# Block 0 of a differential-attention and MoE kernel: four heads of scores at a time, from two row groups

**Trace summary.** How to read it: one execution, slowest core, us unless ns; L and a number is a source line. 1 busy time by engine, 2 the same in 40 slices (tenths; PEclk the granted TensorE clock), 3 DMA queues, 4 the chain that set the end, 5 groups by cost and what they waited for, 6 DMA issues and landing times.

```text
span 208.3 us, 5454 instructions; the slowest of 8 cores (205.1 to 208.3 us)
## 1 busy us (share of the span) xinstructions
PE 183.2 (88%) x1400; PEld 139.2 (67%) x1400; DVE 160.2 (77%) x447; ACT 133.6 (64%) x444; POOL 102.7 (49%) x199
## 2 busy tenths in 40 slices
PE   6998999999669889899899799899797789999980
PEld 2453455557338678777678568678596679999980
DVE  4295637898877997798979989889996627869762
ACT  4269237988765557799998796997998132232210
POOL 7242000386384665574888887838885101222101
PEclk9996555555955979999999999999999799999996
DMA  4855339999930000000000000000000000000000
GB/s 110 269 138 143 88 104 176 295 129 159 259 55 0 0 5 0 2 5 0 3 3 3 0 0 17 3 0 3 0 3 3 13 3 0 3 2 2 3 13 13
DMA packets 14602, 10.55 MB, mean 51 GB/s; under 512 B 1068, under 2 KB 14444, under 8 KB 14572
## 3 DMA queue, kind: packets, MB, share of 16 engines
q1 hardware_dynamic: 14156, 10.07, 20.8%
q10 hardware_dynamic: 416, 0.14, 0.3%
HBM read 8.76 MB, written 1.44 MB: 49 GB/s over the span
## 4 chain that ended last, share of the span: by engine, by line
PE 56%; issue 14%; DVE 12%; POOL 10%; ACT 6%; POOLq 1%; DVEq 1%; ACTq 0%
PE H L987 10%; PE S L924 6%; PE S L930 6%; PE S L987 5%; PE XB L1007 5%; PE OB L1031 4%; ACT ex L550 3%; PE S L933 3%; PE OB L1053 3%; DVE nm L703 3%; POOL rz L491 3%; PE H L887 3%; PE S L1053 2%; PE YB L1053 2%; POOL yacc L515 2%
## 5 line engine op out<-in xcount | busy, mean ns | idle before, releaser
L550 ACT ACTIVATE ex<-S,nm 128x128 f32<-128x128 f32 (+3 forms) x128 | 67.2, 547 | 15.6 <-DVE nm L703 15.5
L703 DVE TENSOR_REDUCE nm<-S 128x1 f32<-128x384 f32 (+3 forms) x88 | 54.6, 634 | 13.3 <-PE S L933 13.0
L491 POOL TENSOR_TENSOR rz<-Z,minus_one 128x1 f32<-128x1 f32 x48 | 27.6, 575 | 30.0 <-ACT ex L550 29.8
L930 PE MATMUL S<-k_stack,q_stack 72*128 72x256 bf16 (+2 forms) x96 | 32.3, 375 | 8.7 <-ACT ex L550 8.1
L581 ACT COPY xT<-XB 128x512 f32<-128x512 f32 (+2 forms) x45 | 23.8, 529 | 11.1 <-PE XB L1007 11.0
L987 PE MATMUL H<-n2T,w1s 128*128 128x128 f32 x160 | 27.5, 297 | 3.0 <-DVE gact L843 2.5
L1007 PE MATMUL XB<-ident,ex 128*128 128x128 f32 x148 | 28.0, 309 | 1.0 <-DVE ex L823 0.7
L550 ACT ACTIVATION_READ_ACCUMULATOR ex<-S,nm 128x1 f32 x128 | 28.7, 224 | 0.0
L566 ACT ACTIVATE th<-H 128x256 f32<-128x256 f32 x40 | 15.8, 395 | 17.1 <-PE H L987 14.3
L987 PEld LDWEIGHTS H<-n2T,w1s 128*128 128x128 f32 x160 | 22.3, 202 | 6.5 <-issue 4.6
L823 DVE SCALAR_TENSOR_TENSOR ex<-ex,negc 128x128 f32<-128x128 f32 (+3 forms) x49 | 25.7, 537 | 1.0 <-POOL negc L492 0.4
(11 more groups left out here) (151 smaller groups left out, 298.7 us busy)
## 6 DMA issues: line engine op xcount, KB each, us to landing
k_stack<-k_parts SPq DMA_DIRECT2D x18, 96.0 KB
w1s<-w SPq DMA_DIRECT2D x1, 1408.0 KB, 9.1
w3s<-w SPq DMA_DIRECT2D x1, 1408.0 KB, 7.7
w2s<-w_full SPq DMA_DIRECT2D x1, 1024.0 KB, 8.3
q_stack<-q_parts SPq DMA_DIRECT2D x9, 96.0 KB
k_parts<-parts SPq DMA_DIRECT2D x6, 128.0 KB, 2.3
k_stack<-k_parts SPq DMA_DIRECT2D x12, 48.0 KB
q_parts<-parts SPq DMA_DIRECT2D x3, 128.0 KB, 2.3
```

Of the source, the lines that this page charges most:

```text
L491: then_wait(gp.tensor_tensor(rz[:, i:i + 1], Z[:, zb, 1, h:h + 1], minus_one[:, :], ALU.pow))
L550: ins = nc.scalar.activation(ex[:, u % EXR, m, 0:N], S[f % RING][:, c * N:(c + 1) * N], ACT.Exp, bias=nm[:, u % NMR, m:m + 1], scale=1.0, ...
L703: v.tensor_reduce(dst, src, AX.X, ALU.max, negate=True).then_inc(nm_ready, 1)
L930: mm(sbank[:, c * N:(c + 1) * N], stacks[0][:, h, j * P:(j + 1) * P], stacks[1 + m][:, h, 0:N], start=(c == 0), stop=False, skip_group_che ...
```

**Starting point.**

| | us |
|---|---|
| median of 2 runs | 211.35 (208.88 to 213.83) |
| profiled execution, its own time | 209.9 |
| its span, slowest of 8 cores (205.1 to 208.3) | 208.3 |
| TensorE busy (matmuls) | 183.2 |
| VectorE busy | 160.2 |
| ScalarE busy | 133.6 |
| GpSimd busy | 102.7 |

**Reference program.**

```
# per core: x is 512 x 128, 16 heads of width 8, 8 experts of width 352, shared expert of width 192
n1 = layernorm(x)
q, k1, k2, v = (n1 @ W.T for W in (Wq, Wk1, Wk2, Wv))     # split in 16 heads
s1, s2 = q @ k1.T * 8**-0.5, q @ k2.T * 8**-0.5           # causal mask
attn = softmax(s1) - sigmoid(lambda_logit) * softmax(s2)
attn = attn / max(sum(|attn|), 1e-6)
x1 = x + layernorm((attn @ v) @ Wo.T)
n2 = layernorm(x1)
comb = top 2 of softmax(n2 @ gate_w.T), else 0
y = sum_e comb[e] * (silu(n2 @ w1[e]) * (n2 @ w3[e])) @ w2[e] + swiglu_shared(n2)
out = x1 + layernorm(y)
```

**Change tried.** In block 0 the heads are taken in the order 0, 1, 4, 5, 2, 3, 6, 7, 8, 9, 12, 13, ... Two fills (four heads) are made together: the products go by turns to the one and the other bank, from two groups of 32 rows, and two mask products follow. The pairs of fills are made at ticks 0, 1, 5 and 9. The value projection is issued behind the first four heads of scores, and the three VectorE steps on lambda behind the first maxima. The other hunks carry the new order of heads to the sums and to the value products.

```diff
--- before.py
+++ after.py
@@ -200,7 +200,17 @@
     fill_of = {reg: f for f, (_, regs) in enumerate(fills) for reg in regs}
 
 
-    made_at = [min(t0, fills[f - RING][0] + (2 * span(t0) <= 512)) if f >= RING else min(f, 1) for f, (t0, _) in enumerate(fills)]
+    FIRST_HEADS = [h0 + i for h0 in range(0, H, 2 * G) for pair in range(0, G, 2) for i in
+                   (pair, pair + 1, G + pair, G + pair + 1)]
+
+    def head(u):
+
+        return FIRST_HEADS[u] if u < H else u % H
+
+
+
+    made_at = [max(0, t0 // 4 * 4 - 3) if t0 < H else min(t0, fills[f - RING][0] + (2 * span(t0) <= 512))
+               for f, (t0, _) in enumerate(fills)]
     fills_made = [[f for f in range(len(fills)) if made_at[f] == t] for t in range(HEADS)]
 
     def heads_at(t, lag):
@@ -549,7 +559,7 @@
                     for c, (u, m) in enumerate(fills[f][1]):
                         ins = nc.scalar.activation(ex[:, u % EXR, m, 0:N], S[f % RING][:, c * N:(c + 1) * N],
                                                    ACT.Exp, bias=nm[:, u % NMR, m:m + 1], scale=1.0,
-                                                   accum_out=Z[:, (u // H) % 2, m, u % H:u % H + 1])
+                                                   accum_out=Z[:, (u // H) % 2, m, head(u):head(u) + 1])
                     ins.then_inc(s_free, 1)
 
                 todo = fills_at[t] if t < HEADS else []
@@ -655,11 +665,6 @@
                     for i in range(G):
                         v.tensor_scalar(q0T[:, i, :], proj_bank[0][:, 0:P], qscale[:, i:i + 1], None,
                                         ALU.mult).then_inc(first_q, 1)
-
-            dve.wait_ge(lam_exp, 1)
-            then_wait(v.tensor_scalar(lam_in[:, :], lam_in[:, :], 1.0, None, ALU.add))
-            then_wait(v.reciprocal(lam_in[:, :], lam_in[:, :]))
-            nlam_mark = note(v.tensor_scalar(nlam[:, :], lam_in[:, :], -1.0, None, ALU.mult))
 
             def route(b, k):
 
@@ -705,6 +710,10 @@
             mark = {}
             sab_mark = rz_mark = negc_mark = 0
             row_max(0)
+            dve.wait_ge(lam_exp, 1)
+            then_wait(v.tensor_scalar(lam_in[:, :], lam_in[:, :], 1.0, None, ALU.add))
+            then_wait(v.reciprocal(lam_in[:, :], lam_in[:, :]))
+            nlam_mark = note(v.tensor_scalar(nlam[:, :], lam_in[:, :], -1.0, None, ALU.mult))
             for t in range(TICKS):
                 def y_wait(use):
                     dve.wait_ge(y_full, y_number[use] + 1)
@@ -830,8 +839,9 @@
                     dve.wait_ge(s_free, fill_of[taken[-1], 1] + 1)
                     if u == 0:
                         after(nlam_mark)
-                    note(v.tensor_tensor(negc[:, i:i + 2], Z[:, 0, 0, u:u + 2], nlam[:, u:u + 2], ALU.mult))
-                    rz_mark = note(v.reciprocal(rz[:, i:i + 2], Z[:, 0, 1, u:u + 2]))
+                    h = head(u)
+                    note(v.tensor_tensor(negc[:, i:i + 2], Z[:, 0, 0, h:h + 2], nlam[:, h:h + 2], ALU.mult))
+                    rz_mark = note(v.reciprocal(rz[:, i:i + 2], Z[:, 0, 1, h:h + 2]))
                 short_steps(3)
 
                 for bi in gated:
@@ -848,7 +858,7 @@
                 if summed:
                     u, w = summed[0], len(summed)
                     dve.wait_ge(*x_ready(summed[-1]))
-                    sab_mark = note(v.tensor_reduce(sab[:, (u // H) % 2, u % H:u % H + w],
+                    sab_mark = note(v.tensor_reduce(sab[:, (u // H) % 2, head(u):head(u) + w],
                                                     ex[:, u % EXR:u % EXR + w, 0, 0:span(u)],
                                                     AX.X, ALU.add, apply_absolute_value=True))
                 if taken:
@@ -897,9 +907,6 @@
             pe.wait_ge(n1t_evac, 2)
             for m in range(3):
                 mm(proj_bank[m][:, :], wp[:, m * D:(m + 1) * D], n1T[:, :], start=True, stop=True).then_inc(proj_full, 1)
-            for b in range(NJ):
-                last = mm(HB[0][:, b * P:(b + 1) * P], n1T[:, b * P:(b + 1) * P], wp[:, 3 * D:4 * D], start=True, stop=True)
-            last.then_inc(v_full, 1)
             pe.wait_ge(mask_ready, 1)
             pe.wait_ge(first_k, 2)
 
@@ -917,18 +924,34 @@
                     if f >= RING:
                         pe.wait_ge(s_free, f - RING + 1)
                     N, w, sbank = span(t0), len(regions), S[f % RING]
-                    if t0 < H:
-                        pe.wait_ge(first_q, t0 % G + 2)
-                        for c, u in enumerate((t0, t0 + 1)):
-                            rows = slice(QUAD * (u // G), QUAD * (u // G + 1))
-                            mm(sbank[:, 2 * c * P:2 * (c + 1) * P], q0T[rows, u % G, :],
-                               k0T[rows, :, :].rearrange("p m n -> p (m n)"),
-                               start=(c == 0), stop=False, skip_group_check=True)
-                    else:
+                    if t0 >= H:
                         for c, (u, m) in enumerate(regions):
                             h, j = u % H, u // H
                             mm(sbank[:, c * N:(c + 1) * N], stacks[0][:, h, j * P:(j + 1) * P],
                                stacks[1 + m][:, h, 0:N], start=(c == 0), stop=False, skip_group_check=True)
+                    mask(f)
+
+                def first_scores(f):
+
+                    if f >= RING:
+                        pe.wait_ge(s_free, f - RING + 1)
+                    if f + 1 >= RING:
+                        pe.wait_ge(s_free, f + 1 - RING + 1)
+                    pe.wait_ge(first_q, head(fills[f][0]) % G + 2)
+                    for c in range(2):
+                        for one in (f, f + 1):
+                            h = head(fills[one][0] + c)
+                            rows = slice(QUAD * (h // G), QUAD * (h // G + 1))
+                            mm(S[one % RING][:, 2 * c * P:2 * (c + 1) * P], q0T[rows, h % G, :],
+                               k0T[rows, :, :].rearrange("p m n -> p (m n)"),
+                               start=(c == 0), stop=False, skip_group_check=True)
+                    mask(f)
+                    mask(f + 1)
+
+                def mask(f):
+
+                    t0, regions = fills[f]
+                    N, w, sbank = span(t0), len(regions), S[f % RING]
                     diagonal = sbank[:, 0:w * N].rearrange("p (w n) -> p w n", n=N)[:, :, N - P:N]
                     mm(diagonal, identb[:, :], maskb[:, 0:w, :], start=False, stop=True,
                        skip_group_check=True).then_inc(s_full, 1)
@@ -965,7 +988,15 @@
 
                 todo = fills_made[t] if t < HEADS else []
                 for f in todo[:1]:
-                    scores(f)
+                    if f < H // 2:
+                        first_scores(f)
+                    else:
+                        scores(f)
+                if t == 0:
+                    for b in range(NJ):
+                        last = mm(HB[0][:, b * P:(b + 1) * P], n1T[:, b * P:(b + 1) * P], wp[:, 3 * D:4 * D],
+                                  start=True, stop=True)
+                    last.then_inc(v_full, 1)
                 tail_products(0)
 
                 for bi in items_at.get(t, ()):
@@ -1007,7 +1038,8 @@
                             last = tr(xt_banks[xt_bank[k]][:, col:col + P], ex[:, u % EXR, 0, c * P:(c + 1) * P], ident[:, :])
                     last.then_inc(xt_full, 1)
                 for f in todo[1:]:
-                    scores(f)
+                    if f >= H // 2:
+                        scores(f)
 
                 u = t - LAG_V
                 if 0 <= u < HEADS and u % G == G - 1:
@@ -1028,7 +1060,8 @@
                     for c, i in order:
                         if grp == HEADS // G - 1 and c == 0:
                             pe.wait_ge(xt_evac, unit_of[u - G + 1 + i] + 1)
-                        last = mm(OB[QUAD * i:QUAD * (i + 1), g * P:(g + 1) * P], vpad[:, c, G * g + i, :],
+                        h = head(u - G + 1 + i)
+                        last = mm(OB[QUAD * (h % G):QUAD * (h % G + 1), h // G * P:(h // G + 1) * P], vpad[:, c, h, :],
                                   xT[:, grp % 2, i, c * P:(c + 1) * P], start=(c == 0), stop=(c == j))
                     last.then_inc(values_done, 1)
                 tail_products(1)
```

**Outcome.** Faster: a run takes 1.9% less time than it did.

| | before | after |
|---|---|---|
| median of all runs | 213.39 us (208.88 to 214.31, 10 runs) | 205.94 us (204.52 to 207.67, 11 runs) |
| ratio | | 0.981, 95% interval 0.975 to 0.987 |
| span of the median core, profiled execution | 206.75 us | 201.6 us |

What follows compares the result with a forecast made beforehand. Block 0 was taken as bound by TensorE at clock 0.50, 3.0 us a fill. Three pairs at 1 us, some 1.8 and up to 0.9 made about 5 us, plus possible clock gain: 205 us, range 199.5 to 210.5.

Steps and rivals of the forecast that it cites:

- Four heads take about 2.0 us instead of 4.0: Block 0 score products on TensorE: neighbouring products in different 32-row groups and banks overlap, taking 2.0 us instead of 4.0.
- A pair's cycle is 5.0 us: Block 0, per pair of fills: 2.0 scores + 0.54 mask + about 0.9 maxima and hand-overs + 1.52 exponentials, instead of 6.0.
- Some 1.8 us because fills 2 and 3 are made at once and early: Start of block 0: some 1.8 us gained as fills 2 and 3 are made together, early and at the upper clock.
- Up to 0.9 us because the value projection leaves the front: Front of block 0: up to 0.9 us gained because the value projection no longer stands there.
- The stacks of block 2 may eat up to 1 us: Block 2's stack loads, still being issued at 34.4 us, may take up to 1 us of an earlier start.
- If the clock recovers earlier, 2 to 4 us more: TensorE's granted clock, 0.50 in block 0: an earlier recovery would give 2 to 4 us beyond the other gains.
- the sum: Block 0 gains: 1 us for each of three pairs, some 1.8 us, up to 0.9 us; about 5 us on the path.
- The term for the clock: The possible extra 2 to 4 us if TensorE's granted clock recovers earlier.

**Why the prediction was right in its mechanism and wrong in its size.**

The main cause of the measured gain is the overlap of two row groups in TensorE: eight score products took 1.13 us instead of 1.96 us. With the heads in natural order, so that the four made together lie in one row group, and all else as in the changed kernel (but for a 0.3 us longer wait ahead of the first pair), the core span (the median span of the cores with a mean granted clock above 0.85) was 207.55 us instead of 202.3 us. These 5.25 us, 4.15 us by the fastest run alone, are as much as the whole gain of 4.0 us or more. The second cause is the shorter front: with it put back, the core span was 204.9 us, 2.6 us more. The two don't add up to the gain. Making four heads together in three banks may cost something by itself: without the overlap the kernel took 1.3 us more than the one before, even with the new front. That is not clear of the noise, though, as its fastest run shows 0.2 us.

Point by point:

- Four heads take about 2.0 us instead of 4.0: right. Four heads took 2.07 us at the lower clock and 1.13 at the upper; in one row group 3.75 and 1.96 us.
- A pair's cycle is 5.0 us: too long. Pairs followed each other in 4.1 to 4.25 us on six of eight cores, as the clock stayed mostly at its upper level where I had reckoned with the lower one.
- Some 1.8 us because fills 2 and 3 are made at once and early: about right. On core 5 both were made by 17.9 us instead of 19.6 us.
- Up to 0.9 us because the value projection leaves the front: right in size (0.8 us), for another reason. The first scores started at about 12.2 us with it ahead or behind. Behind them, it fills time in which TensorE would stand idle. With it and the three steps on lambda put back ahead, the second pair ran at the lower clock on all cores (2.04 to 2.08 us); with lambda's steps alone put back, it took 1.13 us on four cores and 1.29 to 2.07 us on the others. The larger part of the front, the three steps on lambda, 1.8 us, was in the diff, and I did not name it: VectorE took the first maxima at 13.7 us instead of 15.25 us, and the second pair waits for exactly the exponentials that follow.
- The stacks of block 2 may eat up to 1 us: waits came, 2.4 to 5.2 us on six cores. Issuing the load of the FFN weights w3 behind these stacks (core span 202.7 us) moved the waits into block 1, and taking the wait in block 1 away by computing heads 8 to 15 from the stacks of heads 0 to 7 (202.55 us) left those of block 2; neither lowered the core span of 202.3 us. What both cost together stays open. On the core where 3.80 us were waited for a stack, 2.9 us would have gone to waits for exponentials anyway, so 0.9 us are left there.
- If the clock recovers earlier, 2 to 4 us more: it recovered, from about 0.50 to between 0.66 and 1.00 between 20 and 30 us, and shortened block 0. Nothing more came behind it: block 1 took 23.6 us against 23.3 us, and the rest 146.3 us against 146.8 us. VectorE and ScalarE were busy for 9.66 and 9.30 of 10 us in block 1 even before. Still, two cores of the kernel before that had the upper clock there took 22.0 us for it, so part of what the clock gives may have gone into the waits for stacks; no run separates that.

The step that failed is the last, from the sum to the time. The terms came to 5.7 us at most, "about 5 us", and the first exponentials of block 1 did come 6 us earlier in the profiled executions (31.6 us instead of 37.6 us). But from 211.35 us I took 6.35 us, the 5 us of the sum and 1.35 us more, for a clock that would help beyond it, and wrote 205 us, a change of 3.0%, with "faster by over 2%" as the likeliest. The runs gave 4.0 us, 1.9%. The term for the clock was the one put too high: what the clock gave lies in the shorter cycle of block 0, and nothing was measured on top.

The base was too high as well. The 211.35 us was the median of two runs, 208.88 and 213.83 us. The sum was read from a profiled execution of 209.9 us and belongs to that: 5 us less is 204.9 us, or 2.4%, close to the limit; the measured 1.9% lies on its other side, with the limit inside its interval (1.3 to 2.5%). That the measured 205.94 us is so near to 205 us is luck: a fall forecast too large was taken from a base too high.

Why 6 us at the start of block 1 become 5.15 us in the span of the median core and 4.0 us over all runs is not settled. The profiled execution was the fastest of all, 204.52 us. From run to run the cores start their first scores between 12.0 and 15.3 us, and block 1 took 22.1 to 25.9 us on the cores of one run; both are about as large as what is missing.

**What to carry to other kernels.**

If products use 32 of the 128 rows, alternate them between row groups and banks: here the same eight products fell from 1.96 to 1.13 us. When results are made in larger batches in the same few banks, look at the first batch's way through the other engines; three small steps ahead of its first reduction cost about 1.8 us here, more than the value projection's place. And take a sum of microseconds from the run that it was read from, before turning it into a percentage.

**What was not expected of the hardware.**

- The granted clock did not follow the busy time that the profile counts. In the kernel before TensorE was busy for 10.00 of 10.00 us between 20 and 30 us at 0.50; in the changed kernel, core 0, for 6.70 of 10.00 us at 1.00. The Trainium skill, "TensorE: Matmul & The Clock Gate", section "What's actually happening", says that the clock is set by how busy the engine has lately been; these two rows don't bear that out if busy means the time covered by matmuls, as the busier stretch had the lower clock.
- Idle time ahead doesn't settle the clock either. With the whole front put back the second pair took 2.07 us after 3.86 us of idle time, and in the changed kernel 1.13 us after 1.55 us. But with only lambda's steps put back four cores had 1.13 us after 3.2 us of it, and with one row group the second pair ran at the lower clock on four cores (3.75 us) after only 0.5 to 1.1 us. The second pair on core 0 with lambda's steps put back, and on core 4 with one row group:

```profile
17.83 1.13 PE L945 MATMUL S<-k0T,q0T 32*128 32x256 f32 x8 [3.19 <-ACT ex L560]
```

```profile
18.21 3.75 PE L944 MATMUL S<-k0T,q0T 32*128 32x256 f32 x8 [0.77 <-ACT ex L559]
```

- A wait for DMA of 3.80 us can be mostly free: 2.9 us of waits for exponentials stood at the same place without it.
